# Four similarity rows and the last softplus of the second batch are moved behind the first batch's gated products

## What was changed

Rows 4 to 7 of the second batch (numbers 12 to 15), `counter(3)` and the softplus of group 3 leave the stretch ahead of `up(0)`: the rows go among the first hidden products, `counter(3)` behind the last of them. `ps_up` pairs are handed out by a list of turns (12 rows, 8 `up`, 4 rows, 8 `up`). ScalarE loads a table seven times instead of five. One warm-up matmul is added. `weights_high` and `weights_low` steps move; the orders of ScalarE, TensorE, GpSimd and VectorE are new.

The turns of the pairs, and their waits:

```diff
+    EARLY = GT
-        def up_bank(m, j):
-
-            return ps_up[:, 2 * ((m + 1) % 2) + j]
+        pair_turns = [("rows", n) for n in range(NR + EARLY)]
+        pair_turns += [("up", n) for n in range(UP_TURNS)]
+        pair_turns += [("rows", n) for n in range(NR + EARLY, B * NR)]
+        pair_turns += [("up", n) for n in range(UP_TURNS, B * UP_TURNS)]
+
+        def pair(kind, n):
+
+            return 2 * (pair_turns.index((kind, n)) % 2)
+
+        def pair_read(kind, n):
+
+            turn = pair_turns.index((kind, n)) - 2
+            if turn < 0:
+                return None
+            kind, n = pair_turns[turn]
+            return (relu_done if kind == "rows" else gate_done), n + 1
+
+        def up_bank(n, j):
+
+            return ps_up[:, pair("up", n) + j]
...
                 if n >= 2 and h == 0:
-                    pe.wait_ge(relu_done, n - 1)
+                    pe.wait_ge(*pair_read("rows", n))
...
                     n = M * g + m
-                    if n >= 2:
-                        pe.wait_ge(gate_done, n - 1)
-                    else:
-                        pe.wait_ge(relu_done, B * NR)
+                    pe.wait_ge(*pair_read("up", n))
                     for j in range(2):
                         c = off_up + j * HID + m * P
-                        product(up_bank(m, j), c, w_hi[:, c:c + P], a_hi[:, g], a_lo[:, g],
+                        product(up_bank(n, j), c, w_hi[:, c:c + P], a_hi[:, g], a_lo[:, g],
                                 True, True, general).then_inc(up_ready, 1)
```

GpSimd:

```diff
+            n_rows(2)
+            n_rows(3)
             row_length(0)
             row_length(1)
-            n_rows(2)
-            n_rows(3)
             row_length(2)
+            row_length(3)
             rstd_pow(1, 0)
             rstd_pow(2, 0)
             rstd_pow(1, 1)
-            row_length(3)
             rstd_pow(2, 1)
             rstd_pow(1, 2)
             rstd_pow(2, 2)
```

ScalarE:

```diff
             n_high(0)
             n_high(1)
             weights_high(0)
+            weights_high(1)
             relu_sums(0, [0])
+            relu_sums(0, [1])
             root(2)
-            relu_sums(0, [1])
+            root(3)
             relu_sums(0, [2])
-            root(3)
+            attn_weights_high()
             relu_sums(0, [3])
             relu_sums(0, [4])
-            attn_weights_high()
-            relu_sums(0, [5])
-            n_high(2)
             z_size(0)
-            n_high(3)
-            z_positive(0)
-            relu_sums(0, [6])
-            relu_sums(0, [7])
             nc.scalar.preload_act_table_set("natural_log_exp_and_others")
             softplus_exp(0)
+            z_positive(0)
+            n_high(2)
             softplus_ln(0)
+            relu_sums(0, [5])
+            relu_sums(0, [6])
+            n_high(3)
+            relu_sums(0, [7])
+            z_size(1)
+            z_positive(1)
+            softplus_exp(1)
             relu_sums(1, [0])
+            softplus_ln(1)
             relu_sums(1, [1])
-            z_size(1)
-            softplus_exp(1)
             relu_sums(1, [2])
-            softplus_ln(1)
+            weights_high(2)
             relu_sums(1, [3])
-            z_positive(1)
-            relu_sums(1, [4])
-            relu_sums(1, [5])
+            a_high(0)
+            z_size(2)
+            softplus_exp(2)
+            z_positive(2)
+            softplus_ln(2)
             weights_scaled(1)
-            relu_sums(1, [6])
-            weights_high(1)
-            relu_sums(1, [7])
-            z_size(2)
-            a_high(0)
-            softplus_exp(2)
-            z_size(3)
-            z_positive(2)
-            softplus_exp(3)
-            softplus_ln(2)
-            softplus_ln(3)
             nc.scalar.preload_act_table_set("silu_and_others")
             silu(0, [0])
             silu(0, [1])
-            z_positive(3)
+            weights_scaled(2)
             a_high(1)
             silu(0, [2])
+            silu(0, [3])
             up_hi(0, 0)
-            silu(0, [3])
-            weights_high(2)
+            up_hi(0, 1)
             silu(1, [0])
-            up_hi(0, 1)
             up_hi(0, 2)
+            up_hi(0, 3)
             silu(1, [1])
-            weights_scaled(2)
-            up_hi(0, 3)
             silu(1, [2])
+            up_hi(1, 0)
+            up_hi(1, 1)
             silu(1, [3])
             nc.scalar.preload_act_table_set("gelu_and_others")
             gelu(0, 0, [0])
-            up_hi(1, 0)
+            up_hi(1, 2)
             gelu(0, 0, [1])
-            up_hi(1, 1)
-            up_hi(1, 2)
+            up_hi(1, 3)
             gelu(0, 0, [2])
-            up_hi(1, 3)
+            relu_sums(1, [4])
             gelu(0, 0, [3])
             gelu(0, 1, [0])
+            relu_sums(1, [5])
+            norm2(2)
             gelu(0, 1, [1])
+            relu_sums(1, [6])
+            a_high(2)
+            relu_sums(1, [7])
             gelu(0, 1, [2])
-            norm2(2)
             gelu(0, 1, [3])
-            a_high(2)
+            z_size(3)
+            silu(2, [0])
+            silu(2, [1])
+            z_positive(3)
+            nc.scalar.preload_act_table_set("natural_log_exp_and_others")
+            softplus_exp(3)
+            softplus_ln(3)
+            nc.scalar.preload_act_table_set("gelu_and_others")
             gelu(1, 0, [0])
             gelu(1, 0, [1])
+            silu(2, [2])
+            silu(2, [3])
             gelu(1, 0, [2])
-            silu(2, [0])
             gelu(1, 0, [3])
             gelu(1, 1, [0])
+            gelu(1, 1, [1])
             norm2(3)
-            silu(2, [1])
-            gelu(1, 1, [1])
-            a_high(3)
-            silu(2, [2])
-            silu(2, [3])
             up_hi(2, 0)
             up_hi(2, 1)
             up_hi(2, 2)
+            a_high(3)
             gelu(1, 1, [2])
             gelu(1, 1, [3])
             up_hi(2, 3)
             silu(3, [0])
             silu(3, [1])
             gelu(0, 2, [0])
+            silu(3, [2])
             up_hi(3, 0)
-            silu(3, [2])
+            up_hi(3, 1)
             silu(3, [3])
-            up_hi(3, 1)
             up_hi(3, 2)
             gelu(0, 2, [1])
             up_hi(3, 3)
```

TensorE, the feed-forward part and what is ahead of it:

```diff
                 up(0, general, [0])
+                attn_data(2)
                 up(0, general, [1])
                 a_transpose(1)
                 up(0, general, [2])
                 up(0, general, [3])
-                attn_data(2)
+                attn_counter(2)
                 up(1, general, [0])
-                attn_data(3)
                 up(1, general, [1])
-                attn_counter(2)
                 up(1, general, [2])
+                hidden(0, 0, general, [0])
                 up(1, general, [3])
-                hidden(0, 0, general, [0])
                 hidden(0, 0, general, [1])
+                similarity(1, [4])
                 hidden(0, 0, general, [2])
                 hidden(0, 0, general, [3])
                 hidden(0, 1, general, [0])
+                similarity(1, [5])
+                similarity(1, [6])
                 hidden(0, 1, general, [1])
+                similarity(1, [7])
+                a_transpose(2)
                 hidden(0, 1, general, [2])
                 hidden(0, 1, general, [3])
+                counter(3)
+                up(2, general, [0])
+                up(2, general, [1])
                 hidden(1, 0, general, [0])
-                a_transpose(2)
+                attn_data(3)
+                hidden(1, 0, general, [1])
+                up(2, general, [2])
+                up(2, general, [3])
                 attn_counter(3)
-                hidden(1, 0, general, [1])
                 hidden(1, 0, general, [2])
                 hidden(1, 0, general, [3])
-                up(2, general, [0])
                 hidden(1, 1, general, [0])
                 hidden(1, 1, general, [1])
-                up(2, general, [1])
                 down(0, general)
+                hidden(1, 1, general, [2])
                 a_transpose(3)
-                up(2, general, [2])
-                up(2, general, [3])
-                hidden(1, 1, general, [2])
                 hidden(1, 1, general, [3])
                 up(3, general, [0])
                 up(3, general, [1])
...
             n_transpose(0)
+            keep_busy(1)
             n_transpose(1)
...
             similarity(0, [4])
+            counter(0)
             similarity(0, [5])
+            similarity(0, [6])
             n_transpose(2)
-            counter(0)
+            flag_total()
             n_transpose(3)
-            similarity(0, [6])
+            attn_data(0)
             similarity(0, [7])
-            attn_data(0)
+            attn_counter(0)
+            counter(1)
             similarity(1, [0])
+            attn_data(1)
             similarity(1, [1])
-            flag_total()
-            attn_data(1)
-            counter(1)
             similarity(1, [2])
```

(133 more changed lines are left out.)

## What the kernel has to compute

```python
# attention part, data = layernorm(x), per batch of 1024 tokens
sq = jnp.sum(data * data, axis=-1, keepdims=True)
normed = data * jax.lax.rsqrt(jnp.maximum(sq, 1e-12))
sim = jnp.einsum('bnd,bmd->bnm', normed, normed)
counter = jnp.sum(jax.nn.relu(sim), axis=-1, keepdims=True)
counter = jax.nn.softplus(counter @ W1 + b1)
out = jnp.concatenate([data, counter], axis=-1) @ W2
# feed-forward part, x = layernorm(x), D_IN = 128, D_HID = 512
h = jax.nn.silu(_tlin(x, w1_w, w1_s)) * _tlin(x, w2_w, w2_s)
h = jax.nn.gelu(_tlin(h, h1_w, h1_s), approximate=False)
h = jax.nn.gelu(_tlin(h, h2_w, h2_s), approximate=False)
return _tlin(h, w3_w, w3_s)
# the block
x = x + _layernorm(attention(_layernorm(x)))
x = x + _layernorm(feed_forward(_layernorm(x)))
```

## Where the time went without the edit

| what | value |
|---|---|
| time, median of 3 runs | 140.84 us (139.61 to 141.25) |
| profiled execution: own time, span | 139.06 us, 137.3 us |
| mean granted TensorE clock | 0.969 |
| TensorE (PE) busy | 121.5 us, 89% |
| VectorE (DVE) busy | 119.4 us, 87% |
| ScalarE (ACT) busy | 106.2 us, 77% |
| GpSimd (POOL) busy | 23.8 us, 17% |

### Profiler output for the unedited kernel

One profiled execution on the slowest core, in us unless ns is written; L12 is line 12 of the kernel. 1 busy time (PEld: TensorE's weight loads), 2 busy tenths in 40 slices (PEclk: granted clock), 3 DMA queues, 4 the chain that ended last, 5 costly groups with the idle time before them and its releaser, 6 DMA issues.

```text
span 137.3 us, 2416 instructions
## 1 busy us (share of the span) xinstructions
PE 121.5 (89%) x756; PEld 64.6 (47%) x756; DVE 119.4 (87%) x386; ACT 106.2 (77%) x185; POOL 23.8 (17%) x40
## 2 busy tenths in 40 slices
PE   6978999999972999997998999999999999999800
PEld 2333375653461356442445446645644444778600
DVE  0979899998988999979997999999999984988880
ACT  3137899999999789998759769888797777857720
POOL 2010830004342300220070440000000340003000
PEclk9999999999998699999999999999999999999975
DMA  4899300000000000000000000000000000210102
GB/s 158 246 315 403 106 0 5 0 0 2 0 5 0 0 0 0 2 0 0 0 5 0 0 0 0 5 0 0 0 5 5 0 0 0 99 54 20 61 5 81
DMA packets 3757, 5.43 MB, mean 40 GB/s; under 512 B 416, under 2 KB 1824, under 8 KB 3744
## 3 DMA queue, kind: packets, MB, share of 16 engines
q1 hardware_dynamic: 3744, 5.25, 11.5%
HBM read 4.20 MB, written 1.05 MB: 38 GB/s over the span
## 4 chain that ended last, share of the span: by engine, by line
PE 45%; DVE 23%; ACT 16%; issue 5%; POOL 5%; DMA 2%; DVEq 0%; POOLq 0%
PE ps_two L730 14%; PE ps_two L733 14%; POOL rstd L338 5%; DVE stats L950 4%; PE ps_up L730 3%; ACT silu_f L479 3%; PE ps_up L733 3%; ACT relu_sink L413 2%; DVE x L1033 2%; DMA x<-data 2%; PE ps_up L661 2%; DVE mv L953 2%; DVE nrm L983 2%; ACT ho_hi L491 2%; DVE ho_lo L1080 1%
## 5 line engine op out<-in xcount | busy, mean ns | idle before, releaser
L338 POOL TENSOR_TENSOR rstd<-base,neg_half 128x4 f32<-128x4 f32 x11 | 16.2, 1477 | 88.0 <-DVE base L960 88.0
L730 PE MATMUL ps_two<-he_hi,w_hi 128*128 128x512 f16 (+1 forms) x80 | 25.4, 336 | 0.3
L733 PE MATMUL ps_two<-he_lo,w_his 128*128 128x512 f16 (+1 forms) x80 | 25.4, 337 | 0.0
L730 PE MATMUL ps_two<-ho_hi,w_hi 128*128 128x512 f16 x64 | 24.2, 379 | 0.8 <-DVE ho_lo L1080 0.8
L733 PE MATMUL ps_two<-ho_lo,w_his 128*128 128x512 f16 x64 | 24.3, 379 | 0.0
L506 ACT ACTIVATE gelu_f<-ps_two,colk 128x512 f32<-128x512 f32 (+1 forms) x36 | 22.8, 634 | 0.0
L413 ACT ACTIVATE relu_sink<-ps_up 128x1024 f32<-128x1024 f32 x16 | 16.3, 1022 | 1.4 <-PE ps_up L663 1.2
L502 ACT ACTIVATE ho_hi<-ps_two,colk 128x512 f16<-128x512 f32 (+1 forms) x20 | 12.0, 599 | 6.5 <-PE ps_two L733 6.3
L730 PE MATMUL ps_up<-a_hi,w_hi 128*128 128x512 f16 x32 | 13.1, 409 | 3.9 <-DVE a_lo L1057 3.5
L502 ACT ACTIVATE he_hi<-ps_two,colk 128x512 f16<-128x512 f32 x16 | 11.0, 684 | 4.7 <-PE ps_two L733 4.7
L1052 DVE CUSTOM_DVE_ANT_0 ho_lo<-gelu_f,ho_hi 128x512 f16<-128x512 f32 (+1 forms) x20 | 11.2, 581 | 2.8 <-ACT gelu_f L506 2.7
(11 more groups left out here) (129 smaller groups left out, 246.3 us busy)
## 6 DMA issues: line engine op xcount, KB each, us to landing
wf<-h_w SPq DMA_DIRECT2D x2, 1024.0 KB, 9.4
x<-data SPq DMA_DIRECT2D x4, 256.0 KB, 3.3
wf<-up_w SPq DMA_DIRECT2D x1, 512.0 KB, 5.3
out<-x SPq DMA_DIRECT2D x2, 256.0 KB, 2.0
out<-x SPq DMA_DIRECT2D x4, 128.0 KB, 1.7
wf<-w_w SPq DMA_DIRECT2D x1, 256.0 KB, 10.7
aw<-attn_w SPq DMA_DIRECT2D x1, 128.0 KB, 3.9
ident<-identity SPq DMA_DIRECT2D x1, 64.0 KB, 3.1
```

What stands on the lines that cost most here:

```text
L338: nc.gpsimd.tensor_tensor(rstd[:, n - 1, g], base[:, n - 1, g], neg_half[:, 0:GT], ALU.pow).then_inc(rstd_ready[n], 1)
L730: nc.tensor.matmul(dst, w_hi[:, w], hi, start=first, stop=False)
L733: return nc.tensor.matmul(dst, w_for_lo, lo, start=False, stop=last)
```

## On the chip

The kernel now needs 1.7% more time.

The changed kernel takes 142.03 us (median of 4 runs, 141.44 to 143.23), the kernel before 140.28 us in the same comparison. The ratio is 1.0172, with a 95% interval of 1.012 to 1.0224: it is slower, by about 2.4 us if one goes by the ratio (the two medians are 1.75 us apart). The profiled execution of the changed kernel is the longest of its four (143.23 us, span 141.4 us; the other spans are 139.7, 140.1 and 140.3 us), and that of the kernel before was short for it (span 137.3 us).

What follows compares the result with a forecast made beforehand. It took a chain, not an engine's whole load, to bound the kernel where the change acts. A gain of 4.9 us less 3.1 us of costs left 1.8 us, so 139.0 us, range 135.0 to 142.5 us.

Steps and rivals of the forecast that it cites:

- The first up product about 5 us earlier: TensorE's first up product: expected about 5 us earlier, as four rows leave and the first softplus chain comes earlier.
- What can be won is the idle 3.5 us plus about 1.4 us that the low clock cost: TensorE around the first up product: idle wait for a_lo plus half-clock loss, a gain of 4.9 us.
- I take off 2.6 us for the loads: ScalarE: two added table loads of 1.28 us each, taken as a cost of 2.6 us.
- About 0.5 us for a wait of the third group's gates and of a_transpose(3): Third group's gates and a_transpose(3): a wait because their chain starts later, a cost of about 0.5 us.
- The other side: TensorE at a_transpose(3) or up(2): waiting for group 3's late chain loses about 7 us, giving 143 us; slower, chance 0.23.

## Looking back

### Why the prediction was wrong

Forecast were 139.0 us and a gain; measured were 142.03 us and a loss of 1.7%.

**The main cause of the outcome.** In the kernel before, the four similarity rows were not a load that held up the first `up` product. They were the only work that TensorE could do while VectorE, ScalarE and GpSimd run the first batch's chain of softplus, moments and normalisation. Taken away from the kernel before altogether, they make it no faster: ratio 1.0015 (0.9956 to 1.0075), though 5.2 us of TensorE's work are gone; TensorE then waits 6.0 us for the softplus result `sp_hi`. Moved behind the chain with the rest of the front as before, they leave a wait of 5.7 us for it, and the kernel takes 145.7 us instead of 140.0 (about 1 us of this comes from a weight step of VectorE that this kernel also has later). The new front orders repair part of it. `a_transpose(1)`, the end of that chain on TensorE, starts at 44.49 us instead of 47.15, 2.7 us sooner (0.5 us sooner with the rows moved and the old front), while 5.2 us of matmuls more are left behind it. As an estimate that is a loss of 2.5 us; the ratio gives 2.4. In the traces TensorE has lost 3.5 us more by 50 us than in the kernel before (time passed less its matmuls at full clock), and from 50 to 70 us the two lose 1.4 and 1.2 us; the traces are further apart (4.1 us) than the timed runs, as the one of the changed kernel is its longest execution.

**Why the rows earn nothing in their new place.** There was no hole there in the kernel before: TensorE lost 1.2 us from 50 to 70 us. The changed order has one, and the rows only fill it. Without them TensorE waits 4.3 us for the third group's normalisation and 1.3 us for a gelu, loses 6.6 us from 50 to 70 us, and the kernel takes 145.0 us. What opened the hole is not shown. In the changed kernel VectorE runs 9.1 us of weight steps between 53 and 71 us (5.5 + 1.8 + 1.8), in the kernel before 2.4 us; but TensorE's own order changed too, with the third group's transposes three hidden products earlier. The kernel that moved both back in part had a fault of its own (VectorE waited 8.1 us for a_hi) and took 147.1 us. With that same late part it took 149.9 us with the rows back in front, and 146.6 us without them. So in that kernel the rows' leaving the front was worth 2.8 us, and its orders as a whole lost more than that. The new front with the late part of the kernel before, or the changed kernel with only the rows put back, was never run, so it stays open whether some late order would have made the new front pay.

**Point by point.**

- "The first up product about 5 us earlier": it came 4.8 us earlier (43.75 to 38.95 us), and the wait for a_lo fell from 3.5 to 0.4 us. The number was right, the reason only in part. Leaving the rows out of the kernel before did not bring it forward (44.45 us); moving rows, `counter(3)` and the third group's softplus with the old front gave 2.8 us (40.91 us), and the rest came with the new front orders.
- "What can be won is the idle 3.5 us plus about 1.4 us that the low clock cost": this step failed. It took the idle time as what the rows' 5.1 us had kept TensorE from using, when the chain, not the rows, kept it waiting. The chain goes on for the second group behind the first `up` product. The wait came back there as 0.83 us for z_pos and 1.99 us for the normalisation, and ahead of 28 us as waits for lo_any, n_lo and a relu sum. The low clock came back too: 0.61 in 44 to 47 us and 0.82 in 47 to 50 us.
- "I take off 2.6 us for the loads": over-sized, as far as the trace tells. The two loads are there with 1.28 us each, but TensorE lost only 0.7 us from 70 to 90 us, the kernel before 0.9, and none of its waits from 70 to 100 us is longer than 0.2 us. No run left the loads out.
- "About 0.5 us for a wait of the third group's gates and of a_transpose(3)": no such wait stands in the trace behind 70 us. The other side was named as 143 us by a wait of 7 us for the late softplus; the time came near by luck, as that wait did not occur. The time was lost ahead of 50 us.
- That the new front's own waits (1.44 us of ScalarE for a transfer, 1.2 us of TensorE for lo_any) cost the time was my first theory afterwards, and it fell. With ScalarE's early weight step moved back, TensorE reached `a_transpose(1)` only 0.5 us sooner, and the ratio stayed at 1.0147. With the old front, which has neither wait, the kernel was slower still.

The Trainium skill's page "ScalarE: Activation LUTs", section "What ACT_TABLE_LOAD costs", states 1283 ns for a load and some 1380 ns of drain, 2.66 us for each switch. The trace agrees on the load (1283 ns). It doesn't show the drain: the loads at 77.73 and 80.34 us are followed by activations at 79.03 and 81.63 us, 1.30 us behind the start of each, so the measured cost decides.

### What to carry to other kernels

Before work is moved out of a crowded stretch, ask what the waiting engine would do instead. Leave the work out once, in the old place and in the new: if the time stays, the work was free there, and moving it can only pay if the chain it covered gets shorter by as much. Judge a quicker chain by its last link ahead of the stretch in which the bounding engine is always fed (here `a_transpose(1)`, 2.7 us), not by the first one that moves (the first `up` product, 4.8 us). And look for what the new place gets its room from: a hole that the same change opened is no room.

### What the runs showed of the hardware

The low clock after a pause does not follow from the pause's length alone. In the changed kernel and in the one with ScalarE's step moved back, TensorE waits the same 2.0 us ahead of `a_transpose(1)`, starting it at 44.49 and at 44.00 us. Stretches of the changed kernel, then of the other:

```profile
44.00:47.00 3.00, 2.51 (x9) 1.29 (x10) 2.95 (x6) 2.77 (x5) 0.00 (x0) 0.61 0.00 0
47.00:50.00 3.00, 3.00 (x22) 1.67 (x21) 1.88 (x3) 1.98 (x5) 0.00 (x0) 0.82 0.00 0
```

```profile
44.00:47.00 3.00, 2.90 (x22) 1.74 (x23) 3.00 (x5) 3.00 (x6) 0.00 (x0) 1.00 0.03 5
47.00:50.00 3.00, 2.58 (x17) 1.07 (x15) 2.72 (x6) 3.00 (x6) 0.00 (x0) 1.00 0.00 0
```

Only the first falls, and the same 24 matmuls from `a_transpose(1)` to the second group's first `up` product take 4.57 us there (44.49 to 49.06) and 3.26 us in the other (44.00 to 47.26): 1.3 us for the clock. The four executions of the changed kernel differ likewise: mean clock 0.972 with a span of 141.4 us, 0.976 with 140.3, 0.984 with 140.1, 0.987 with 139.7. At the low clock the six `up` matmuls behind `a_transpose(1)` start 0.43 us apart, elsewhere 0.22 us. The Trainium skill's page "TensorE: Matmul & The Clock Gate", section "Wait — 56ns, not 53.3ns?", has 426.7 and 215.7 ns for 512 columns at the two levels; by that the trace agrees.
